# A new order at the borders of the last layer, and all seven sums of a pair on VectorE

### What does this kernel compute?

```python
def _L1_ffn_ref(input, SU_ug, SU_dp, Wscale_ug, Wscale_dp, W_up, W_gate, W_down):
    HIDDEN = 512
    INTER = 2048
    SCALE = 64.0
    ...
    n = SU_ug.shape[0]
    x = input.reshape(-1, n)
    x = fwht(x * SU_ug) / SCALE
    x_up = x @ W_up.T * (Wscale_ug[:INTER] * SCALE)
    x_gate = x @ W_gate.T * (Wscale_ug[INTER:] * SCALE)
    x = jax.nn.silu(x_gate) * x_up
    x = fwht(x * SU_dp) / SCALE
    x = x @ W_down.T * (Wscale_dp * SCALE)
    return x.reshape(input.shape)
x = x + _L1_xattn_ref(_layernorm(x, axis=-1), ctx_1024, mask_BxS2_bf1, L1_xattn_Wq, L1_xattn_Wk, L1_xattn_Wv, L1_xattn_Wo)
x = x + _L1_ffn_ref(_layernorm(x, axis=-1), L1_ffn_SU_ug, L1_ffn_SU_dp, L1_ffn_Wscale_ug, L1_ffn_Wscale_dp, L1_ffn_W_up, L1_ffn_W_gate, L1_ffn_W_down)
```

### Which lines change?

At the entry, GpSimd works on rows 4 and 5 behind the border and not ahead of it; VectorE takes the four row statistics together and splits the second weight tile later. From row 8 on VectorE multiplies by the signs. Turned rows are taken between gate and up of the next step, the statistics and norms go to other steps, and the new order of p1 to p7 puts p5 third. At flushes two kept tiles are split ahead. The down events of the last step are reordered, and the last group accumulates in the gate and up banks. VectorE reads p5 from its bank for both sums; ScalarE's copy and GpSimd's two adds are gone.

```diff
@@ cross attention, GpSimd and VectorE
                 next_rstd(1)
-                row_fly(pool, L, TT)
-                row_fly(pool, L, TT + 1)
...
-                                split_gate_up_lo(dve, G, L, 1)
...
-                next_stats(TT)
-                next_stats(TT + 1)
+                for t in range(TT, 2 * TT):
+                    next_stats(t)
                 proj_low(FINAL_PV, o_hi[out_buf(B - 1, 1)], o_lo[out_buf(B - 1, 1)])
+                split_gate_up_lo(dve, G, L, 1)
                 for tt in range(TT - len(psO)):
-                    next_stats(TT + 2 + tt)
                     add_x(GROUPS * B - 1, B - 1, tt)
@@ rows
+VECTOR_ROWS = 2 * TT
+def row_sign(eng, L, t):
+    if t == VECTOR_ROWS:
+        eng.wait_ge(L.signed, t)
+    eng.wait_ge(L.normed, t + 1)
+    eng.tensor_tensor(L.row[t % 2], L.row[t % 2], L.row[3], ALU.mult).then_inc(L.signed, 1)
...
@@ last layer
+        last_banks = [psG[1], psU[1], psG[0], psU[0]]
...
-        TURNS = {0: (4,), 1: (5,), 2: (6, 7), 15: (8, 9), 16: (10,), 17: (11,), 18: (12, 13), 19: (14,), 20: (15,)}
-        ROTATES = {1: 2, 2: 3, 17: 4, 18: 5, 19: 6, 20: 7}
-        NORMS = {1: (6,), 2: (7,), 9: (8,), 10: (9,), 16: (10, 11), 17: (12,), 18: (13,), 19: (14, 15)}
-        STATS = {6: 2, 8: 3}
+        TURNS = {0: (4,), 1: (5, 6), 2: (7,), 15: (8, 9), 16: (10,), 17: (11, 12), 18: (13,), 19: (14, 15)}
+        ROTATES = {1: 2, 2: 3, 16: 4, 17: 5, 18: 6, 19: 7}
+        NORMS = {1: (6,), 2: (7,), 11: (8, 9), 16: (10, 11), 17: (12,), 18: (13, 14), 19: (15,)}
+        STATS = {6: (8,), 7: (9,), 8: (10,), 9: (11,), 11: (12, 13, 14, 15)}
+        RSTD = {10: 2, 12: 3}
...
-        PRODUCTS = "p5", "p1", "p2", "p6", "p7", "p3"
-        SUMS = "gate_a", "p1_p6", "p1_p6_p7", "gate_b", "up_a"
+        PRODUCTS = "p1", "p2", "p5", "p6", "p7", "p3"
+        SUMS = "gate_a", "p1_p6", "p1_p6_p5", "p1_p6_p7", "up_b", "gate_b", "up_a"
...
-                def add_p5(q):
-
-                    pool.wait_ge(M.p5_copied, q + 1)
-                    pool.wait_ge(M.added, added_count(q, "p1_p6"))
-                    if q:
-                        pool.wait_ge(M.kept_ready, q)
-                    pool.tensor_tensor(part[2], part[0], kept[q % KEPT], ALU.add).then_inc(M.p5_added, 1)
-                    pool.wait_ge(M.added, added_count(q, "p1_p6_p7"))
-                    pool.tensor_tensor(kept[q % KEPT], part[0], kept[q % KEPT], ALU.add).then_inc(M.p5_added, 1)
...
-                        act.activation(kept[q % KEPT], bank_p5[:], ACT.Copy).then_inc(M.p5_copied, 1)
...
                     dve.tensor_tensor(part[0], bank_p6[:], part[0], ALU.add).then_inc(M.added, 1)
+                    if q:
+                        dve.wait_ge(M.kept_ready, q)
+                    dve.wait_ge(M.added, added_count(q, "p1_p6"))
+                    dve.tensor_tensor(part[2], bank_p5[:], part[0], ALU.add).then_inc(M.added, 1)
...
                     dve.tensor_tensor(part[0], bank_p7[:], part[0], ALU.add).then_inc(M.added, 1)
+                    if q >= KEPT:
+                        dve.wait_ge(M.tail_ready, q - KEPT + 1)
+                    dve.wait_ge(M.added, added_count(q, "p1_p6_p7"))
+                    dve.tensor_tensor(kept[q % KEPT], bank_p5[:], part[0], ALU.add).then_inc(M.added, 1)
...
@@ TensorE
+                        if i == 0 and s:
+                            turns(s - 1)
...
-                        if ev.start and ev.group:
+                        if ev.start and down_bank(ev, lt) is not psY[lt]:
+                            pe.wait_ge(M.added, added_count(len(TAILS) - 1, ("up_b", "up_b", "gate_b", "up_a")[lt]))
+                        elif ev.start and ev.group:
                             pe.wait_ge(M.y_added, TT * (ev.group - 1) + lt + 1)
...
-                    if s == LAST_PLAIN:
-                        turns(s)
+                    if s == NSTEPS - 1:
+                        down_kept(st.tail[0])
                         down_step(s)
-                        rotates(s)
+                        for r in st.tail[1:]:
+                            down_kept(r)
+                    elif s == LAST_PLAIN:
+                        down_step(s)
```

More of the change, by code:

```diff
@@ L2774, in __init__ @@
         self.tail = []
-        self.pairs = self.event = 0
+        self.pairs = self.event = self.first = 0
 class Event:
@@ L2803, in final_events @@
 def final_events(steps):
-    events = []
+    batches = []
+    for st in steps:
+        batches += [st.batch] + [PAIR_BATCHES[st.pair][1]] * len(st.tail)
+    events, group = [], -1
     for s, st in enumerate(steps):
         st.pairs = sum(r.kind == "pair" for r in steps[:s])
[L2808 to L2818, removed]
+        st.first = len(events)
+        members = [Event(st.batch, st.j)] + [Event(PAIR_BATCHES[st.pair][1], steps[r].j) for r in st.tail]
+        for d, ev in enumerate(members, st.first):
+            ev.start = d == 0 or batches[d - 1] != ev.batch
+            ev.stop = d + 1 == len(batches) or batches[d + 1] != ev.batch
+            group += ev.start
+            ev.group = group
+        own = members[0]
+        if s == len(steps) - 1:
+            members[0:2] = members[1::-1]
+        st.event = st.first + members.index(own)
+        for r, ev in zip(st.tail, [ev for ev in members if ev is not own]):
+            steps[r].read = st.first + members.index(ev)
+        events += members
     return events
@@ L2859, in final_buffers @@
     L.normed = sem("normed")
+    L.signed = sem("signed")
     L.flown = sem("flown")
@@ L2905, in row_norm @@
                    scale=L.R.rstd[:, t:t + 1]).then_inc(L.normed, 1)
-FLY = 5
+FLY = 4
+VECTOR_ROWS = 2 * TT
[4 more added lines that the diff above has]
+    eng.tensor_tensor(L.row[t % 2], L.row[t % 2], L.row[3], ALU.mult).then_inc(L.signed, 1)
 def row_fly(pool, L, t):
+    if t < VECTOR_ROWS:
+        row_sign(pool, L, t)
     fly = Chain(pool, L.flown, FLY * t)
-    pool.wait_ge(L.normed, t + 1)
+    pool.wait_ge(L.signed, t + 1)
     row, half = L.row[t % 2], L.row[2]
-    fly.link(pool.tensor_tensor(row, row, L.row[3], ALU.mult))
     def butterfly(dst, src, view):
@@ L3063, in final_ffn @@
         M.p1_copied = sem("p1_copied")
-        M.p5_copied = sem("p5_copied")
         M.added = sem("products_added")
-        M.p5_added = sem("p5_added")
         M.kept_ready = sem("kept_ready")
@@ L3103, in bank_of, with down_bank @@
             return (psG, psU)[i][s % 2]
+        def down_bank(ev, lt):
+            return last_banks[lt] if ev is EVENTS[-1] or ev.group == EVENTS[-1].group else psY[lt]
         with nc.Block() as block:
@@ L3127, in _ @@
                         load_gate_up(sp, io, G, L, s + 3)
-                    for d in range(st.event, st.event + 1 + len(st.tail)):
+                    for d in range(st.first, st.first + 1 + len(st.tail)):
                         next_down(d)
@@ L3160, in t4 @@
                     pool.tensor_tensor(X.raw_t4, X.raw_a[1], X.raw_t2, ALU.subtract).then_inc(M.t_even, 1)
-                def add_p5(q):
-                    pool.wait_ge(M.p5_copied, q + 1)
-                    pool.wait_ge(M.added, added_count(q, "p1_p6"))
-                    if q:
-                        pool.wait_ge(M.kept_ready, q)
-                    pool.tensor_tensor(part[2], part[0], kept[q % KEPT], ALU.add).then_inc(M.p5_added, 1)
-                    pool.wait_ge(M.added, added_count(q, "p1_p6_p7"))
-                    pool.tensor_tensor(kept[q % KEPT], part[0], kept[q % KEPT], ALU.add).then_inc(M.p5_added, 1)
+                row_fly(pool, L, TT)
+                row_fly(pool, L, TT + 1)
                 for s in range(NSTEPS):
@@ L3174, in _ @@
                         weight_sums(s + 1)
-                    if is_pair(s):
-                        add_p5(STEPS[s].pairs)
                     if s in (PLAIN - 1, LAST_PLAIN):
@@ L3179, in _ @@
                         t4(STEPS[s + 1].pair)
-                    if s in STATS:
-                        rstd(STATS[s])
+                    if s in RSTD:
+                        rstd(RSTD[s])
                     for t in NORMS.get(s, ()):
@@ L3263, in _ @@
                         split_gate_up(s + 1)
+                        if s == PLAIN - 1:
+                            x_high(0, "b1")
+                            x_high(0, "b2")
+                            x_high(0, "t1")
                         plain_silu(s)
@@ L3266, in _ @@
                             split_down(st.event)
+                        beside(s - 1)
                         if s == PLAIN - 1:
                             split_sums(s + 1)
[L3269 to L3274, removed]
                             x_high(0, "t2")
@@ L3279, in _ @@
                         if s == LAST_PLAIN:
-                            split_sums(s + 1)
+                            split_down(st.event + 1)
+                            tail_high(s, 0)
+                            split_down(st.event + 2)
+                            tail_high(s, 1)
```

(135 more changed lines are left out.)

12 lines of the change are left out of this document (removed).

### Where does the old version spend its time?

How to read it: one execution, slowest core, us unless ns; L and a number is a source line. 1 busy time by engine, 2 the same in 40 slices (tenths; PEclk the granted TensorE clock), 3 DMA queues, 4 the chain that set the end, 5 groups by cost and what they waited for, 6 DMA issues and landing times. The chain is left out here.

```text
span 2281.0 us, 32353 instructions
## 1 busy us (share of the span) xinstructions
PE 2195.0 (96%) x10903; PEld 1826.5 (80%) x10903; DVE 1522.1 (67%) x3103; ACT 1125.6 (49%) x1996; POOL 660.1 (29%) x611
## 2 busy tenths in 40 slices
PE   8999999999999999999999999999978889899998
PEld 6778788889999877888888888888767768777876
DVE  6854365646777686777777777777766766577665
ACT  5532211114665567666666666666654434444433
POOL 4423455511111260001000100001233564545332
PEclk9999999999999999999999999999999999999999
DMA  6422221117777783000101111001002112122211
GB/s 224 138 97 79 71 55 33 33 63 264 275 266 284 241 287 121 28 28 28 37 18 37 37 32 32 28 28 37 10 1 97 56 43 82 61 73 77 87 56 60
DMA packets 88286, 205.44 MB, mean 90 GB/s; under 512 B 9136, under 2 KB 30128, under 8 KB 85360
## 3 DMA queue, kind: packets, MB, share of 16 engines
q1 hardware_dynamic: 79936, 177.00, 22.8%
q0 software_dynamic: 8240, 27.01, 4.7%
HBM read 160.20 MB, written 43.78 MB: 89 GB/s over the span
## 5 line engine op out<-in xcount | busy, mean ns | idle before, releaser
L2187 POOL TENSOR_TENSOR route_kv_lo<-route_rows,route_kv_hi 128x1024 fp32r<-128x1024 f32 x32 | 76.9, 2404 | 693.8 <-ACT route_kv_hi L2226 693.7
L2252 ACT ACTIVATE route_weights<-route_weights,xa_minus_max 128x512 f32<-128x512 f32 x256 | 184.8, 722 | 186.8 <-DVE xa_minus_max L2413 186.7
L2429 DVE TENSOR_TENSOR xa_late_hi<-xa_ps_t,route_wv_hi 128x512 fp32r<-128x512 f32 x256 | 174.7, 682 | 120.2 <-ACT route_wv_hi L2261 120.1
L2261 ACT ACTIVATE route_wv_hi<-xa_ps_t 128x512 fp32r<-128x512 f32 x256 | 151.3, 591 | 96.3 <-PE xa_ps_t L2623 67.5
L2413 DVE CUSTOM_DVE_ANT_0 route_weights<-xa_ps_s,route_mask_bias 128x512 f32<-128x512 f32 x256 | 175.3, 685 | 0.6 <-issue 0.6
L2623 PEld LDWEIGHTS xa_ps_t<-ident,route_weights 128*128 128x128 f32 x1024 | 126.6, 140 | 36.3 <-issue 3.7
L2623 PE MATMUL xa_ps_t<-ident,route_weights 128*128 128x128 f32 x1024 | 153.3, 272 | 1.9 <-DVE xa_late_hi L2429 1.9
L94 PE MATMUL xa_ps_p<-route_wv_hi,route_kv_hi 128*128 128x512 f32 x288 | 119.2, 414 | 3.3 <-DVE xa_late_hi L2429 1.7
L1098 ACT ACTIVATE moe_silu<-moe_ps_gate 128x512 f32<-128x512 f32 x44 | 26.2, 596 | 190.3 <-PE moe_ps_gate L96 190.2
L94 PE MATMUL xa_ps_p<-late_xT_hi,late_wq_hi 128*128 128x512 f32 (+1 forms) x264 | 114.0, 432 | 0.1
L1545 POOL DMA_INDIRECT route_rows<-moe_xn,route_slot_token x39 | 44.4, 1137 | 239.4 <-PE ex_ps_t L1837 182.8
(11 more groups left out here) (654 smaller groups left out, 6840.2 us busy)
## 6 DMA issues: line engine op xcount, KB each, us to landing
route_weights<-in_ffn_w SPq DMA_DIRECT2D x37, 512.0 KB, 3.6
route_weights<-in_expert_w SPq DMA_DIRECT2D x12, 1408.0 KB, 6.7
route_weights<-wd_folded SPq DMA_DIRECT2D x64, 256.0 KB, 2.6
ex_w_raw<-in_expert_w SPq DMA_DIRECT2D x10, 1408.0 KB, 6.5
moe_y<-ex_y SPq DMA_DIRECT2D x39, 256.0 KB, 3.5
route_weights<-in_expert_w SPq DMA_DIRECT2D x12, 768.0 KB, 8.7
ex_w_raw<-in_expert_w SPq DMA_DIRECT2D x11, 768.0 KB, 8.2
route_weights<-in_xa_w SPq DMA_DIRECT2D x16, 512.0 KB, 3.6
```

Of the source, the lines that this page charges most:

```text
L2187: pool.tensor_tensor(kvl[b % 2][:], rawkv[b % 2], f32(kvh[b % 2][:]), ALU.subtract).then_inc(M.kv_ready, 1)
L2252: act.activation(prob[slot][:], prob[slot][:], ACT.Exp, bias=nmx[:, slot:slot + 1], scale=-1.0, accum_out=tot[:, slot:slot + 1]).then_inc( ...
L2261: act.activation(PTh[:, :, tt * P:(tt + 1) * P], psT[tt % 2][:].rearrange("p (k n) -> p k n", k=TT), ACT.Copy).then_inc(M.pt_hi, 1)
L2429: dve.tensor_tensor(PTl[:, :, tt * P:(tt + 1) * P], psT[tt % 2][:].rearrange("p (k n) -> p k n", k=TT), f32(PTh[:, :, tt * P:(tt + 1) * P] ...
```

### What were the times without the change?

| what | value |
|---|---|
| median of 3 runs | 2288.93 us (2288.21 to 2289.54) |
| profiled execution | 2282.78 us, span 2281.0 us |
| last layer | from 1711 us to the end |
| busy in the span | PE 2195.0 us (96%), DVE 1522.1 (67%), ACT 1125.6 (49%), POOL 660.1 (29%) |
| VectorE add from a bank, `L3439`, 27 times | 691 ns each |
| ScalarE copy of p5, `L3288`, 16 and 11 times | 592 and 588 ns each |
| GpSimd adds of p5, `L3168` / `L3170`, 16 + 11 times each | 1.35 / 2.07 us each |

### Did it help?

Run time went down by 2.5%.

The changed kernel takes 2228.76 us (median of 4 runs, 2227.87 to 2233.91), the kernel before 2288.57 us beside it; the estimated ratio is 0.9746, 95% interval 0.9728 to 0.9765. That is 59.8 us faster, and outside the predicted 2240 to 2274.

A forecast was written before the change was run, and what follows sets the result against it. TensorE was taken to bound the last layer wherever it has its operands, so only idle time and low clock could be won: 9 + 2 + 11 + 7 + 6 - 2 = 33 us, giving 2256 us, range 2240 to 2274.

The forecast's parts named there:

- idling at the entry of the layer: Entry of the last layer: of 12.88 us TensorE idling, about 9 us won by moving rows 4 and 5 behind the border.
- waits for split weights and sums: Inside the last layer: 11 of 15 us won, as GpSimd's two adds per pair go and products needing the sums start later.
- waits for kept tiles and for x: Last layer: waits of 7.7 and 2.9 us; two tiles split ahead and other banks for the last group win 7.
- TensorE's clock: Low clock after idling: 2 us won at the entry's matmuls, 6 us back in the layer's several slow windows.
- cost of the sums on VectorE: Two more adds of about 0.69 us per pair on VectorE cost perhaps 2 to 3 us at flushes and openings.
- VectorE has room in the steady run: Steady run of pairs: VectorE goes from 24.17 to about 28.7 us busy of 40, still short of full, costing nothing.
- feared hold of 1.5 us on a bank in each of the 27 pairs: VectorE's seven dependent adds, with signs and splits, hold a bank from TensorE: 40 us lost against 33, 2296 us; slower 0.04.

### Why the gain was larger than predicted

**The outcome.** 59.8 us were won; 33 were forecast. Faster was right, and so was the way: TensorE does the same work, and the gain is idle time and low clock. What failed were sizes, the clock first. The forecast's terms against the two traces, which show 54.7 of the 59.8 us:

| term | forecast, us | traces, us |
|---|---|---|
| idling at the entry of the layer | 9 | 12.3 |
| waits for split weights and sums | 11 | 15.3 |
| waits for kept tiles and for x | 7 | 6.7 |
| TensorE's clock (2 at the entry, 6 in the layer) | 8 | 18.5 |
| waits for the last hidden tile and for rotated rows | none | 6.4 |
| cost of the sums on VectorE; waits for turned rows and for the gate sum, which grew | -2 | -5.1 |

The traces' column makes 54.1 us; small differences of other waits are the rest.

**The main cause is that work beside the matmuls came at the wrong time; the engine of the two sums is the smaller part.** (The layer has 37 steps: 0 to 4 and 16 to 20 take one batch, the others, called pair steps, take two.) With everything changed but the two sums, which stayed on GpSimd, the kernel took 2238.5 us, 49.7 less than before. With the two sums alone moved to VectorE it took 2270.1, 18.1 less. Together they bring 59.8, so 8.0 us can be had either way. Undone one at a time in the changed kernel, the parts cost:

| undone | median, us | more, us | of it in the layer's trace |
|---|---|---|---|
| the entry of the layer | 2243.3 | 14.6 | 15.5 in the whole span |
| the places of statistics, roots and the norms of two rows | 2239.5 | 10.7 | 9.8 |
| the two sums on VectorE | 2238.5 | 9.7 | 7.1 |
| the places of the last rows | 2234.7 | 5.9 | 3.2 |
| p5 as the third product | 2228.5 | none | none |

That is 40.9 us. The other 18.9 were not isolated by a run of their own. The traces put 6.7 at the end of the kernel, where the stretch behind the last hidden product fell from 26.0 to 19.3 us: it stays 19.3 with the sums on GpSimd and is 27.4 in the kernel before with the sums alone moved, so it belongs to the new order and the new banks there. About 6 stand in steps 5 to 10, where two parts of the change cover for each other, and about 3 each in steps 16 to 21 and 22 to 36, where kept tiles are flushed.

**The entry was counted as 9 us of waiting and 2 of clock; it was 12.3 and 2.4.** The forecast kept 3.9 us for the border behind GpSimd's last instruction. With GpSimd done early the engines start 2.3 us after VectorE's last add, while TensorE still works for most of that time, and TensorE itself idles 0.63 us where it idled 12.88. The 12 matmuls behind it took 5.4 us and take 3.0.

**The waits for the split weights and sums were counted as 11 of 15 us, for GpSimd's two adds that go and for the later start of p5.** All 15.3 us of these waits went, and the reason was half wrong. Most of them fell in steps 5 to 10, a stretch that lost 15.0 us (11.6 of waits, since 4.2 us for x of the first pair are waited for there now, and 3.4 that fit the clock). Its time, in us:

| sums of p5 | four statistics in a step | statistics spread |
|---|---|---|
| GpSimd | 92.0 | 77.8 |
| VectorE | 84.1 and 84.8 (two kernels) | 77.0 |

With the sums on VectorE, spreading the statistics, roots and norms brings 7.8 us (84.8 to 77.0), shown by undoing just that. With the sums on GpSimd the new order brings 14.2 (92.0 to 77.8), but the kernels of these two times differ in the rest of the change too, so the statistics are shown as the cause only by the other pair. GpSimd's adds cost 7.9 us where four statistics and a root stood ahead of the sums of weights, and 0.8 us in the new order. The late start of p5 gave nothing there, since the kernel with p5 first takes the same 2228.5 us. The diff moved the statistics, and the forecast gave them no term.

**Moving the sums still pays 9.7 us, 7.1 of it in the layer, mostly at the flushes.** With GpSimd's adds put back TensorE waits 7.8 us for the adds to x that free the banks of the down product, and 3.3 without them. One add cost GpSimd 1.35 or 2.07 us on the mean behind a ScalarE copy of 0.59, and costs VectorE 0.69 from the bank. By the Trainium skill, GPSIMD Engine Reference, section Engine selection, two-input elementwise work is about twice as slow on GpSimd, and GpSimd has no way to PSUM. The trace agrees for the first add, 1.35 against 0.69 us; the second, at 2.07, is three times as slow.

**Kept tiles and x were counted as 7 us, and their waits fell by 6.7.** The forecast read the waits for kept tiles as 7.7 us. They were 10.7, as every second kept tile is split into another buffer (`mask_room`, 3.0 us), and they fell to 3.6, while the wait for x went from 2.9 to 3.3. That the size came out is partly luck. What had no term is the wait for the last hidden tile, 3.4 us before and 0.2 after, and the waits for rotated rows, 3.2 us before and none after. On the other side the waits for rows that GpSimd turns grew from 3.8 to 7.1 us. Steps 16 to 21, with rows and a flush, gained 7.2 us, of which the places of the rows make 3.2.

**The clock is the step that failed most: it was counted as 8 us and was 18.5.** The same 10903 matmuls kept TensorE busy for 2195.0 us before and 2176.5 after. The forecast took one window of 40 us with a clock of 0.91 (3.6 us) and guessed at the rest. (1 - 0.988) x 2281.0 is 27 us and (1 - 0.998) x 2226.3 is 4 us of full clock not granted, and the busy time says how much of the difference fell under work. By the Trainium skill, TensorE: Matmul & The Clock Gate, section What's actually happening, the slow level is the default and activity releases it; the trace agrees at the entry, where the level behind 12.9 us of idling is 1.2 GHz (starts 0.43 us apart) and behind 0.6 us 2.4 GHz (0.23).

**That VectorE has room in the steady run was right:** a pair step takes 12.24 us in both kernels, with VectorE busy for 29.9 of 40 us where 28.7 were forecast. The 2 us that the sums on VectorE were to cost at flushes and openings are seen in one place at most: with the sums alone moved, only the stretch behind the last hidden product grew, from 26.0 to 27.4 us, at a clock of 0.87 against 0.93. The changed kernel pays elsewhere. Its steps 1 to 3 are 3.2 us longer, of which 1.8 come back when rows 4 and 5 are turned ahead of the border again; step 4 is 4.0 us shorter.

**The feared hold of 1.5 us on a bank in each of the 27 pairs did not come.** TensorE waited twice for the gate sum that frees a bank, 1.8 us in all.

### What carries over to other kernels?

Where small side work (statistics, roots, norms) shares an engine with a chain that each step needs, try spreading it over the steps, or putting it into a step with other slack, before moving the chain to another engine: here the new order with the sums left on GpSimd brought steps 5 to 10 to 77.8 us, and the faster engine in the old order only to 84.1. End a block on the engine that bounds it: rows that GpSimd turned ahead of the border, and that could wait until behind it, cost 14.6 us there. And take the price of a low clock from TensorE's busy time for a fixed number of matmuls, not from one window.

### What was not expected of the hardware?

A tiny GpSimd instruction changes its length with its surroundings: the add of epsilon to 128x4 variances took 0.23 us ahead of the entry of the layer and 1.11 us behind step 6. The timeline of the kernel before shows both; what lengthens it was not tried.

```profile
1695.73 0.23 POOL L135 TENSOR_SCALAR late_ln_var_eps<-late_ln_mean_var 128x4 f32<-128x4 f32 x1 [22.46 <-DVE late_ln_mean_var L154]
...
1795.98 1.11 POOL L135 TENSOR_SCALAR late_ln_var_eps<-late_ln_mean_var 128x4 f32<-128x4 f32 x1 [6.27 <-DVE late_ln_mean_var L154]
```
